# Attention scores as three fp16 products, and expert weights in longer DRAM runs

**Profiler page.** How to read it: one execution, slowest core, us unless ns; L and a number is a source line. 1 busy time by engine, 2 the same in 40 slices (tenths; PEclk the granted TensorE clock), 3 DMA queues, 4 the chain that set the end, 5 groups by cost and what they waited for, 6 DMA issues and landing times. The chain is left out here.

```text
span 2923.3 us, 50665 instructions
## 1 busy us (share of the span) xinstructions
PE 2656.4 (91%) x16228; PEld 1714.6 (59%) x16228; DVE 1873.2 (64%) x4603; ACT 1502.2 (51%) x4527; POOL 1403.9 (48%) x1495
## 2 busy tenths in 40 slices
PE   3899999999999999999999999999994899979872
PEld 2566666666666666666666666666653445447661
DVE  5666667666666666676667666666663677647661
ACT  4555555555555555555555555555542333337661
POOL 3445444544544454455445444544430466646653
PEclk9899999999999999999999999999997899989996
DMA  4500000000000000000000000000002221439995
GB/s 165 182 1 15 1 30 1 16 30 1 1 16 30 1 16 7 24 1 15 30 1 1 16 30 1 1 16 15 1 1 105 83 77 43 145 108 251 266 252 146
DMA packets 94018, 156.67 MB, mean 54 GB/s; under 512 B 13367, under 2 KB 47415, under 8 KB 92928
## 3 DMA queue, kind: packets, MB, share of 16 engines
q1 hardware_dynamic: 77296, 132.91, 14.1%
q0 software_dynamic: 16384, 16.33, 3.0%
q10 hardware_dynamic: 80, 4.19, 0.4%
HBM read 120.31 MB, written 81.40 MB: 69 GB/s over the span
## 5 line engine op out<-in xcount | busy, mean ns | idle before, releaser
L391 ACT ACTIVATE prob<-score_ps,neg_max 128x512 f32<-128x512 f32 (+3 forms) x512 | 271.1, 530 | 393.8 <-DVE neg_max L550 334.7
L275 POOL TENSOR_TENSOR parts<-qk,rope 128x640 f32<-128x640 f32 x128 | 197.1, 1540 | 411.2 <-issue 350.5
L747 PE MATMUL score_ps<-kr_t,qr_t 128*128 128x512 f32 (+3 forms) x1024 | 362.4, 445 | 7.8 <-ACT prob L391 7.7
L304 POOL TENSOR_TENSOR decay<-keys 128x512 f32<-128x512 f32 x128 | 134.1, 1047 | 365.3 <-DVE keys L598 365.3
L772 PE MATMUL out_ps<-prob_t,val 128*128 128x512 f32 (+3 forms) x1024 | 298.2, 434 | 9.7 <-ACT prob_t L397 9.7
L558 DVE TENSOR_SCALAR prob<-prob,inv_sum 128x512 f32<-128x512 f32 (+3 forms) x512 | 249.4, 487 | 18.0
L550 DVE TENSOR_REDUCE neg_max<-score_ps 128x1 f32<-128x512 f32 (+3 forms) x512 | 243.5, 485 | 24.5 <-PE score_ps L749 21.5
L772 PEld LDWEIGHTS out_ps<-prob_t,val 128*128 128x128 f32 x1024 | 185.6, 190 | 117.1 <-issue 61.2
L429 ACT ACTIVATE soft<-qk,neg_top 128x128 f32<-128x128 f32 x640 | 247.1, 387 | 6.0 <-DVE neg_top L572 2.5
L605 DVE TENSOR_TENSOR q_dec<-tr_ps,decay 128x512 f32<-128x512 f32 x128 | 88.2, 689 | 230.7 <-ACT decay L445 218.1
L814 PE MATMUL qkv_ps<-wq_high,x_t_high 128*128 128x512 f16 x512 | 196.3, 383 | 15.8 <-DVE wkv_low L498 15.8
(11 more groups left out here) (264 smaller groups left out, 7534.9 us busy)
## 6 DMA issues: line engine op xcount, KB each, us to landing
held_expert_w<-in_L_ffn_W_gate_dram SPq DMA_DIRECT2D x32, 512.0 KB
held_expert_w<-in_L_ffn_W_up_dram SPq DMA_DIRECT2D x32, 512.0 KB
held_expert_w<-in_L_ffn_W_down_dram SPq DMA_DIRECT2D x32, 512.0 KB, 7.7
rows<-const_empty_dram SPq DMA_DIRECT2D x1, 10560.0 KB, 39.9
e_xg<-rows SPq DMA_DIRECT2D x32, 330.0 KB
x_in<-_attn_hidden_states_dram SPq DMA_DIRECT2D x8, 1024.0 KB, 5.3
x_acc<-_attn_hidden_states_dram SPq DMA_DIRECT2D x8, 1024.0 KB, 5.3
x<-x_acc SPq DMA_DIRECT2D x8, 1024.0 KB, 4.4
```

Of the source, the lines that this page charges most:

```text
L275: nc.gpsimd.tensor_tensor(parts[:, 1, :].rearrange("p (h d) -> p h d", d=HALF), qk[:].rearrange("p (h d) -> p h d", d=HALF), rope[:, i, 1: ...
L304: nc.gpsimd.tensor_tensor(decay[:, 0:NSUB * P].rearrange("p (c s) -> p c s", s=P), mid.to_broadcast([P, NSUB, P]), run.unsqueeze(1).to_bro ...
L391: nc.scalar.activation(prob[:, i % 2, 0:w], score_ps[i % 2][:, 0:w], ACT.Exp, bias=neg_max[:, j:j + 1], accum_out=row_sum[:, j:j + 1]).the ...
L747: nc.tensor.matmul(score_ps[i % 2][:, 0:w], qr_t[p][:, h, i * P:(i + 1) * P], kr_t[p][:, 0:w], start=True, stop=False)
```

**Starting point.**

| | us |
|---|---|
| median of 3 runs | 2926.61 (2925.88 to 2929.5) |
| the profiled execution, its own time | 2925.3 |
| span of its trace | 2923.3 |
| attention, from the head's end to the last unit | about 80 to 2215 |
| routing and shared expert | about 2230 to 2600 |
| experts, first to last add | 2627 to 2889 |

**Task.**

```python
sk, sq = rotary(k), rotary(q)
scores = einsum('bqhd,bkhd->bhqk', sq, sk) * D ** -0.5
attn = softmax(where(causal, scores, min))
y = einsum('bhqk,bkhd->bqhd', attn, sv)
S = S * exp(g_t) + k_t v_t;  o_t = q_t S        # gated linear attention, token by token
x = x + (0.5 * y + 0.5 * o) @ Wo
...
Xp = x[slots_token].reshape(E, C, d)
G = einsum('ecd,edi->eci', Xp, W_gate)
U = einsum('ecd,edi->eci', Xp, W_up)
Y = einsum('eci,eid->ecd', silu(G) * U, W_down)
out = zeros.at[slots_token].add(Y * slots_w)
```

**Change tried.** The turned queries and keys are kept as fp16 pairs. ACT writes the high halves with the two instructions that wrote the f32 tiles; a new function on VectorE, `turned_low`, makes the low halves from PSUM and the high ones, between `decays` and `apply_decays`; a score is then three fp16 matmuls and the mask matmul. In the experts' weights a partition holds 4 neighbouring rows (2 for down) instead of every 128th, so that each run in DRAM is 4 KB long; TensorE takes the columns of `xg` and of the gate and up parts with a stride to match. On SP, the weights of expert e + 1 are asked for in front of the tokens of expert e.

```diff
--- before.py
+++ after.py
@@ -62,8 +62,8 @@
         ident_b = sb("ident_b", [P, P], BF16)
         future_b = sb("future_b", [P, P], BF16)
-        qr_t = [sb(f"qr_t{n}", [P, G, SEQ]) for n in range(2)]
-        kr_t = [sb(f"kr_t{n}", [P, SEQ]) for n in range(2)]
+        qr_t = [sb(f"qr_t{n}", [P, 2, G, SEQ], FP16) for n in range(2)]
+        kr_t = [sb(f"kr_t{n}", [P, 2, SEQ], FP16) for n in range(2)]
         val = [sb(f"val{n}", [P, NT, DH]) for n in range(2)]
         q_in = [sb(f"q_in{n}", [P, G, SEQ - P]) for n in range(2)]
         local = [sb(f"local{n}", [P, NT, G, P]) for n in range(2)]
@@ -139,12 +139,14 @@
         soft_key_ready = sem("soft_key_ready")
         soft_query_ready = sem("soft_query_ready")
         keys_turned = sem("keys_turned")
+        kr_high_ready = sem("kr_high_ready")
         kr_t_ready = sem("kr_t_ready")
         keys_copied = sem("keys_copied")
         span_ready = sem("span_ready")
         diffs_ready = sem("diffs_ready")
         decay_ready = sem("decay_ready")
         queries_turned = sem("queries_turned")
+        qr_high_ready = sem("qr_high_ready")
         qr_t_ready = sem("qr_t_ready")
         soft_turned = sem("soft_turned")
         k_dec_ready = sem("k_dec_ready")
@@ -179,7 +181,8 @@
         def flat(t):
             return t.rearrange("p a b c -> p (a b c)") if len(t.shape) == 4 else t.rearrange("p a b -> p (a b)")
-        stage = [flat(t[:]) for t in (local[0], local[1], prob_t, x_acc, qr_t[1], qr_t[0])]
+        stage = [flat(t[:]) for t in (local[0], local[1], prob_t, x_acc)]
+        stage += [flat(qr_t[n][:]).bitcast(F32) for n in (1, 0)]
         wo_stage = stage[1:5]
         STAGES = len(stage)
@@ -436,11 +439,11 @@
                 act.wait_ge(q_in_ready, (NT - 1) * ua + max(i - 1, 0))
                 act.wait_ge(state_ready, (NT - 1) * ua + i)
                 nc.scalar.activation(span[:], tr_ps[0][:, 2 * P:4 * P], ACT.Exp).then_inc(span_ready, 1)
-                nc.scalar.activation(kr_t[p][:, i * P:(i + 1) * P], tr_ps[0][:, 0:P], ACT.Copy,
-                                     scale=float(DH) ** -0.5).then_inc(kr_t_ready, 1)
+                nc.scalar.activation(kr_t[p][:, 0, i * P:(i + 1) * P], tr_ps[0][:, 0:P], ACT.Copy,
+                                     scale=float(DH) ** -0.5).then_inc(kr_high_ready, 1)
                 act.wait_ge(queries_turned, a + 1)
-                nc.scalar.copy(qr_t[p][:, :, i * P:(i + 1) * P],
-                               tr_ps[1][:].rearrange("p (h t) -> p h t", t=P)).then_inc(qr_t_ready, 1)
+                nc.scalar.copy(qr_t[p][:, 0, :, i * P:(i + 1) * P],
+                               tr_ps[1][:].rearrange("p (h t) -> p h t", t=P)).then_inc(qr_high_ready, 1)
                 act.wait_ge(diffs_ready, a + 1)
                 nc.scalar.activation(decay[:], decay[:], ACT.Exp).then_inc(decay_ready, 1)
@@ -597,6 +600,15 @@
                 dve.wait_ge(k_dec_ready, a)
                 nc.vector.tensor_copy(keys[:], tr_ps[0][:, P:3 * P]).then_inc(keys_copied, 1)
+            def turned_low(a, i, p):
+                t = slice(i * P, (i + 1) * P)
+                dve.wait_ge(kr_high_ready, a + 1)
+                nc.vector.scalar_tensor_tensor(out=kr_t[p][:, 1, t], in0=tr_ps[0][:, 0:P], scalar=float(DH) ** -0.5,
+                                               in1=kr_t[p][:, 0, t], op0=ALU.mult, op1=ALU.subtract).then_inc(kr_t_ready, 1)
+                dve.wait_ge(qr_high_ready, a + 1)
+                nc.vector.tensor_tensor(qr_t[p][:, 1, :, t], tr_ps[1][:].rearrange("p (h t) -> p h t", t=P),
+                                        qr_t[p][:, 0, :, t], ALU.subtract).then_inc(qr_t_ready, 1)
+
             def apply_decays(a, ua, i, p):
                 dve.wait_ge(decay_ready, a + 1)
                 dve.wait_ge(local_done, a)
@@ -664,6 +676,7 @@
                         normalise(c, s, 0)
                     if prepare and s:
                         decays(NT * ua + s - 1)
+                        turned_low(NT * ua + s - 1, s - 1, p)
                         apply_decays(NT * ua + s - 1, ua, s - 1, p)
                     if c is not None:
                         if s < G - 1:
@@ -696,6 +709,7 @@
                     out_low(c, G - 1)
                 if prepare:
                     decays(NT * ua + NT - 1)
+                    turned_low(NT * ua + NT - 1, NT - 1, p)
                 if c is not None:
                     residual(c, b, g, PROJECTION[:2])
                 if prepare:
@@ -744,8 +758,9 @@
                     pe.wait_ge(x2_added[0], NT // 2 * c - 1)
                 else:
                     pe.wait_ge(x2_added[i % 2], NT // 2 * c)
-                nc.tensor.matmul(score_ps[i % 2][:, 0:w], qr_t[p][:, h, i * P:(i + 1) * P], kr_t[p][:, 0:w],
-                                 start=True, stop=False)
+                for n, (q_, k_) in enumerate(THREE):
+                    nc.tensor.matmul(score_ps[i % 2][:, 0:w], qr_t[p][:, q_, h, i * P:(i + 1) * P], kr_t[p][:, k_, 0:w],
+                                     start=(n == 0), stop=False)
                 nc.tensor.matmul(score_ps[i % 2][:, i * P:w], future_b[:], ident_b[:], start=False,
                                  stop=True).then_inc(scores_done, 1)
@@ -1003,9 +1018,9 @@
 def load_expert(eng, held, w_gate, w_up, w_down, e):
     n = e % SETS
-    eng.dma_start(held.gate(n), w_gate[e].rearrange("(c p) i -> p c i", p=P)).then_inc(held.up_loaded[n], 16)
-    eng.dma_start(held.up(n), w_up[e].rearrange("(c p) i -> p c i", p=P)).then_inc(held.up_loaded[n], 16)
-    eng.dma_start(held.down(n), w_down[e].rearrange("(c p) d -> p c d", p=P)).then_inc(held.down_loaded[n], 16)
+    eng.dma_start(held.gate(n), w_gate[e].rearrange("(p c) i -> p c i", p=P)).then_inc(held.up_loaded[n], 16)
+    eng.dma_start(held.up(n), w_up[e].rearrange("(p c) i -> p c i", p=P)).then_inc(held.up_loaded[n], 16)
+    eng.dma_start(held.down(n), w_down[e].rearrange("(p c) d -> p c d", p=P)).then_inc(held.down_loaded[n], 16)
 def routing_phase(nc, x2, router_w, e_bias, shared_gate, shared_up, shared_down, consts, acc_dram, rows_dram, held,
@@ -1685,9 +1700,9 @@
             for e in range(XS):
                 load_x(e)
             for e in range(XS, E_):
-                if e >= SETS:
-                    sp.wait_ge(w_low, 3 * (e - SETS + 1))
-                    load_expert(sp, held, w_gate, w_up, w_down, e)
+                if e + 1 >= SETS and e + 1 < E_:
+                    sp.wait_ge(w_low, 3 * (e + 1 - SETS + 1))
+                    load_expert(sp, held, w_gate, w_up, w_down, e + 1)
                 load_x(e)
             sp.wait_ge(added, ONE_ADD * E_)
             copy_half(sp, 0)
@@ -1835,7 +1850,7 @@
                     if n_ct * e + j >= 2:
                         pe.wait_ge(xp_ready, n_ct * e + j - 1)
                     for d in range(DC):
-                        ins = nc.tensor.transpose(tr_ps[j % 2][:, d * ct:(d + 1) * ct], xg[n][:, j, d * P:(d + 1) * P],
+                        ins = nc.tensor.transpose(tr_ps[j % 2][:, d * ct:(d + 1) * ct], xg[n][:, j, 0:DM].rearrange("p (q c) -> p c q", c=DC)[:, d, :],
                                                   ident[0:ct, 0:ct])
                     ins.then_inc(turned, 1)
@@ -1848,7 +1863,7 @@
                     for f in range(FC):
                         for d in range(DC):
                             for m, (x_, w_) in enumerate(THREE):
-                                ins = nc.tensor.matmul(ps[e % 2][:, f * cap:(f + 1) * cap], w_part[e % 2][w_][:, d, f * P:(f + 1) * P],
+                                ins = nc.tensor.matmul(ps[e % 2][:, f * cap:(f + 1) * cap], w_part[e % 2][w_][:, d, :].rearrange("p (q f) -> p f q", f=FC)[:, f, :],
                                                        xp_t[e % 2][x_][:, d, :], start=(d == 0 and m == 0),
                                                        stop=(d == DC - 1 and m == 2))
                     ins.then_inc(done, 1)
```

**Predicted.** VectorE's loop was taken to set most attention steps, and POOL's chain of adds behind full DMA rings the expert stage. From 2925.3 us, -29 (scores) and -16 (weight runs) gave 2880.3, with the median's 1.3 about 2881; range 2856 to 2910.

**After the run.** The kernel now needs 0.93% less time.

The changed kernel took 2898.93 us, the median of 4 runs (2896.66 to 2901.33); before, in the same runs, 2926.24 (4 runs). The ratio is 0.9907, 95% interval 0.9894 to 0.9919: about 27 us faster. The forecast was 2881 with a range of 2856 to 2910; the sign and the range held, and the term of the expert stage did not. The measured time is close to the first rival's, 2897, which the range had taken in: the attention stage gives nearly all, the weights' longer runs nothing that the time can tell.

The account below looks back on a forecast made before the run.

Parts of the forecast that it names:

- the term of the expert stage: Expert stage: 4 KB weight runs save .6 us per expert on the add chain for 27 experts, -16 us (0 to -23).
- the first rival: Expert stage: run length buys nothing, the adds go on at 8.45 us; 2897 us in all, chance .17.
- Scores: Attention: three fp16 products per score save .9 us a unit over 32 units, -29 us (-15 to -36).
- The bound at which TensorE binds: Attention: upper bound of the scores' gain, .54 us a head over 128 heads, 69 us; as a rival 2842 us, chance .07.
- the first step: Attention, first step to second: the next head's two maxima wait less and run shorter, together .35 us per unit.
- a unit's start: Attention, TensorE-bound start: scores of 512 and 384 columns save about .38 us, the wait for 256 columns .11.
- the last step: Attention, end of a unit: the last head's score of 128 columns saves .055 us before a TensorE-bound stretch.
- Low halves: Attention: VectorE's two added subtractions per step fit its idle wait for the decay, 0 us, with .59 us cover left.
- the fourth rival: Attention: the low halves don't fit VectorE's idle time; up to 2987 us, chance .06.
- Strided operands: Expert stage: TensorE's strided loads of xg, gate and up hide under matmuls, 0 us; upper bound 4.2 plus .7 us per expert.
- The order on SP: Expert stage: weights of e+1 in front of tokens of e hold up nothing, 0 us; 4.69 once if cover is gone.
- The forecast's own case: Whole kernel: attention -15 to -36, runs -7 to -23 and a little slack give 2862 to 2895 us, chance .60.

Follow-up runs that it names:

- the kernel without weights: Changed kernel with no weight load in the expert stage, experts from the sixth on using the weights of the first five: 2863.27 us, ratio 0.9777 to before.

**Why the prediction was right, and where it was wrong.**

**Scores, -29 forecast, -26 measured.** The reading of VectorE's loop was right. The bound at which TensorE binds (69 us) did not come, though TensorE was busy 98% of the time; 20.4 of the 21.5 us of waits for scores came back. Term by term: the first step saved .37 (.35 forecast) in 30 of 32 units; a unit's start .58 (.38 + .11 forecast) at most of them and .38 at those that begin a new sequence; the last step, 10.57, saved nothing where .055 was forecast. Two of the seven starts of a new sequence were 30.7 instead of 29.44: the clock fell there, 1.3 us each.

**Low halves, 0 forecast.** Right, with its cover: .59 of idle time left was forecast, .51 was there, and the rows took .29 and .69 (forecast .42 and .69). Taking the cover away cost 58 us. Part of that came the way that the fourth rival named: through TensorE's update, which had only .29 us of cover.

**Runs of 4 KB, -16 forecast, -3 at most measured, and no more than scatter.** This is the step that failed: "It reaches the add chain one for one as long as the rings are full." The saving on the transfer was .58 us per expert, as forecast, but the chain's interval grows by only about .3 us for each microsecond of weights. By POOL's rows an add interval is two issues, 4.0 us in the middle of the stage both before and after, and behind them the wait for the landing, 4.6 before and 4.4 after, 3.35 at the end where no weights move. The weights lengthen that wait by some 1.2 us and the issues by .4 (3.6 in the kernel without weights), although their transfer is 4.7 us long before and 3.9 at 401 GB/s. What remains would move while POOL issues; that is argued from these durations and was not tried by itself. My mistake was to read a DMA share of .96 over 160 us as a full queue in front of every add; the share of the interval that the weights add, 8.60 less the 7.0 of the last six, would have bounded the gain at once (1.6 us for 4.69 us of transfer, so .2 us for .6, some 5 us in all). Whether any of it is left is not settled: the middle intervals differ by .05 in the one pair and .17 in the other, and traces of one and the same stage differ by .16.

The Trainium skill's rule (DMA: Bandwidth & Descriptors, Specifications, 512 B for the line rate) gave the first rival's time by another way: by it 1 KB runs would already have the full rate. The traces disagree with that: the rate does differ, 324 against 401 GB/s. The first rival's time came about through the chain, not through the rate.

**Strided operands, 0 forecast.** Right in sum. The rows, by line and form, the last number the idle time; L1838 is the kernel before, the others the changed one:

```profile
L1838 PEld LDWEIGHTS e_tr_ps<-held_ident,e_xg 80*128 80x128 f32 x256 | 20.6, 144 | 10.1 <-DMA e_xg<-rows 10.1
...
L1853 PEld LDWEIGHTS e_tr_ps<-held_ident,e_xg 80*128 80x128 f32 x256 | 33.4, 217 | 10.0 <-DMA e_xg<-rows 10.0
...
L1866 PEld LDWEIGHTS e_gate_ps<-e_xp_t_low,e_wg_high 128*128 128x128 f16 x256 | 25.7, 101 | 0.0
```

Columns 4 B apart cost nothing (101 ns, 103 before). Columns 16 B apart made the transposes' loads 217 ns, where the contiguous ones before took 144, and the eight transposes 1.13 us instead of .72. TensorE's unhindered period went from 6.77 to 6.88, well below the chain's 8.4:

```profile
2623.00 1.13 PE L1853 MATMUL e_tr_ps<-held_ident,e_xg 80*128 80x80 f32 x8
...
2629.88 1.13 PE L1853 MATMUL e_tr_ps<-held_ident,e_xg 80*128 80x80 f32 x8
```

The Trainium skill (Advanced Engine Details and Errata, SBUF Cachelines) says that at least two accesses to a 16 B line are needed to absorb the memory's latency, and that a new line at each access costs; both rows agree with it.

**The order on SP, 0 forecast.** Right in sum, as two things of about 3 us that cancel: the first five experts, whose intervals got longer by some .65, and the later ones, whose intervals got shorter by some .15.

**The range.** The forecast's own case was put at 2862 to 2895, but its smallest terms, -15 and -7, add up to 2905; the range to 2910 covers that all the same. The sum missed by 18 us, and the term of the runs, 16, is nearly all of it.

**What to carry to other kernels.**

An engine that is busy 98% of the time need not be the one that sets the steps: give another engine one instruction more in a unit that has it, and see whether the step grows by its price. A transfer that gets shorter is worth only the part of it that the waiting chain feels; take the difference between intervals with and without that traffic as the bound, not the busy share of the queues. And work put into idle time is free up to that idle time and dear behind it: here .51 us on VectorE stood between nothing and 58 us.

**What the hardware showed unexpectedly.**

TensorE's clock answers to work taken from it. With f32 scores, and with four fp16 products, the granted clock read 1.00 in each 100 us from 100 to 2100. With three products it fell at two of the seven starts of a new sequence, in the gap in which TensorE waits for ACT; in the other six traces with three products at one or two of them, and not always the same ones; with one product at all seven. The changed kernel, 372 to 378 us, and the same stretch of a later unit where it did not fall:

```profile
372.00:374.00 2.00, 1.02 (x2) 0.64 (x3) 2.00 (x5) 1.97 (x8) 1.10 (x1) 0.84 0.07 22
374.00:376.00 2.00, 2.00 (x4) 0.90 (x3) 1.93 (x5) 1.96 (x11) 1.65 (x2) 0.50 0.00 0
376.00:378.00 2.00, 2.00 (x14) 1.82 (x14) 1.02 (x4) 0.20 (x1) 1.35 (x2) 0.80 0.00 0
...
636.00:638.00 2.00, 0.97 (x5) 0.49 (x4) 2.00 (x6) 1.81 (x7) 1.47 (x1) 1.00 0.15 55
638.00:640.00 2.00, 2.00 (x12) 1.44 (x11) 1.93 (x5) 1.97 (x11) 1.28 (x2) 1.00 0.03 8
```

Before the fall TensorE was busy 1.02 of 2 us, in the other unit .97 and its clock stayed: rows this close don't tell the two apart, and what decides between them stays open. The fall costs 1.3 us here. With one product the falls at the seven starts cost some 2.4 us each (30.0 to 31.5 against 28.56) and took back more than half of what leaving out two products saved in attention, some 28 us.
